# Number table of the one-hot comparisons in PSUM, one bank for the dense sums, last slot keys among the first sparse groups

**Profile.** How to read it: one execution, slowest core, us unless ns; L and a number is a source line. 1 busy time by engine, 2 the same in 40 slices (tenths; PEclk the granted TensorE clock), 3 DMA queues, 4 the chain that set the end, 5 groups by cost and what they waited for, 6 DMA issues and landing times.

```text
span 1120.9 us, 23055 instructions
## 1 busy us (share of the span) xinstructions
PE 980.2 (87%) x8257; PEld 637.1 (57%) x8257; DVE 834.2 (74%) x2678; ACT 637.5 (57%) x1217; POOL 847.9 (76%) x811
## 2 busy tenths in 40 slices
PE   5778888888888888988989989999999999999983
PEld 2246555555555555655656656666566666666652
DVE  8735676597776788667867878778877888878554
ACT  4663234554664476456746666566656676766633
POOL 7767777877777777777877777777777777777772
PEclk8785889899999999999999999999999999999997
DMA  8887123233333333333333333333333333333342
GB/s 251 226 255 238 50 57 85 65 103 93 84 85 91 89 98 88 85 89 83 96 93 90 98 90 104 89 90 96 101 88 96 93 96 95 101 93 92 100 114 59
DMA packets 95859, 117.37 MB, mean 105 GB/s; under 512 B 20092, under 2 KB 81400, under 8 KB 95737
## 3 DMA queue, kind: packets, MB, share of 16 engines
q0 software_dynamic: 36800, 76.33, 25.4%
q1 hardware_dynamic: 57080, 37.80, 11.7%
q10 hardware_dynamic: 1856, 1.68, 0.6%
HBM read 99.74 MB, written 16.00 MB: 103 GB/s over the span
## 4 chain that ended last, share of the span: by engine, by line
PE 50%; POOL 15%; DMA 10%; ACT 8%; issue 8%; DVE 7%; DVEq 0%; POOLq 0%; ACTq 0%
PE psf L1009 22%; POOL xg L521 15%; PE psb L995 9%; DMA xg<-x_split,idx 7%; PE pAB L952 4%; PE psg L977 4%; ACT mem L1118 4%; PE pAB L938 4%; DMA xg<-in_x,idx 2%; PE pAB L955 2%; PE psg L973 2%; PE psg L982 1%; DVE ohk L580 1%; ACT L1105 1%; DVE ohk L776 1%
## 5 line engine op out<-in xcount | busy, mean ns | idle before, releaser
L521 POOL DMA_INDIRECT xg<-x_split,idx x680 | 720.1, 1059 | 207.3 <-issue 177.4
L1009 PE MATMUL psf<-mem 128*128 128x384 bf16 x2548 | 572.2, 331 | 15.1 <-ACT mem L1118 15.0
L1118 ACT CAST mem<-psb 128x432 f16<-128x432 f32 x832 | 400.1, 524 | 315.4 <-PE psb L995 313.7
L995 PE MATMUL psb<-ohk,ohl 128*128 128x108 bf16 (+3 forms) x1801 | 388.7, 261 | 17.1 <-ACT mem L1118 12.3
L776 DVE TENSOR_TENSOR ohk<-iota,prm 128x392 bf16<-128x392 f16 (+3 forms) x842 | 311.3, 410 | 76.5 <-PE psb L995 74.4
L1009 PEld LDWEIGHTS psf<-mem 128*128 128x128 f16 x2548 | 216.1, 99 | 108.4 <-ACT mem L1118 22.0
L995 PEld LDWEIGHTS psb<-ohk,ohl 128*128 128x128 bf16 x1801 | 173.3, 100 | 154.6 <-ACT mem L1118 29.1
L784 DVE TENSOR_TENSOR ohl<-iota,prm 128x512 bf16<-128x512 f16 x421 | 175.5, 417 | 0.0
L807 DVE TENSOR_TENSOR mem<-mem,psg 128x112 f32 (+10 forms) x192 | 56.7, 296 | 133.1 <-PE psg L982 119.5
L977 PE MATMUL psg<-ohs,xg 128*128 128x56 bf16 (+9 forms) x2040 | 107.2, 196 | 49.7 <-DMA xg<-x_split,idx 45.5
L977 PEld LDWEIGHTS psg<-ohs,xg 128*128 128x128 bf16 x2040 | 90.4, 97 | 74.1 <-DMA xg<-x_split,idx 53.5
(11 more groups left out here) (126 smaller groups left out, 757.0 us busy)
## 6 DMA issues: line engine op xcount, KB each, us to landing
xg<-x_split,idx POOLq DMA_INDIRECT x680
x_split<-mem SPq DMA_DIRECT2D x24, 384.0 KB
xb<-in_xT SPq DMA_DIRECT2D x49, 128.0 KB
arena<-in_xN SPq DMA_DIRECT2D x49, 128.0 KB
arena<-in_x SPq DMA_DIRECT2D x24, 256.0 KB, 6.6
out<-spill SPq DMA_DIRECT2D x18, 128.0 KB
out<-arena SPq DMA_DIRECT2D x17, 128.0 KB
out<-arena SPq DMA_DIRECT2D x112, 8.0 KB
```

The costliest lines, as they stand in the source:

```text
L521: pool.indirect_dma_start(out=xg[:, p % RING, :] if split else xg32(p % RING), out_offset=None, in_=x_d if split else x, in_offset=bass.In ...
L995: ins = pe.matmul(psb[:, bank % NB, held * HC:(held + m) * HC], ohl[:, e % KB, :], ohk[:, e % KB, d * HC:(d + m) * HC], start=(k == 0), st ...
L1009: pe.matmul(psf[:, q % 2, 0:3 * H], Bb[q % 2][0:kk, HT + h, :], xs[0:kk, h, :, :].rearrange("p c f -> p (c f)"), start=(h == 0), stop=(h = ...
L1118: act.copy(Bb[q % 2][:, :, n:n + MOST], psb[:, bank % NB, 0:MOST * HC].rearrange("p (d h) -> p h d", h=HC)).then_inc(S["s_eb"], 1)
```

**Old kernel.**

- median of 3 runs: 1119.0 us (1114.2 to 1120.01)
- profiled execution, its own time: 1122.97 us, span 1120.9 us
- PE busy: 980.2 us (87%)
- DVE busy: 834.2 us (74%)
- ACT busy: 637.5 us (57%)
- POOL busy: 847.9 us (76%)
- PE busy, 500 to 700 and 700 to 900 us: 185.01 and 187.59 of 200 us
- PE busy, 75 to 300 us: 189.31 of 225 us
- one gather from x_split, shortest, median, longest: 942, 948, 3629 ns
- chain that ended last: PE 50%, POOL 15%, DMA 10%, ACT 8%, issue 8%, DVE 7%

**Reference program.**

```python
src_h = h[src] @ W_msg.T + b_msg
msg = src_h + edge_embed[clip(edge_type, 0, 8)]
messages = segment_sum(msg, dst, num_segments=12500)
gi = messages @ W_ih.T + b_ih
gh = h @ W_hh.T + b_hh
r = sigmoid(i_r + h_r); z = sigmoid(i_z + h_z)
n = tanh(i_n + r * h_n)
h_new = (1 - z) * n + z * h
out = layernorm(x + h_new)
```

**Patch.**

- The numbers 0, 1, 2, ... as f16, which every one-hot comparison reads as its first or second input, are copied once from SBUF (`iota`) into a PSUM bank of their own (`table_bank`) and read from there (`count_up`).
- That bank is taken from `psf`, which had two and now has one. So the first F of a block waits for the copy (C) of the block before, where it waited for that of the block before that. In the list, S, T and C of a block move to shares 0.02, 0.06 and 0.10 of the next block, and that block's F items start at 0.17. The split of x cycles through three banks, not four.
- The third piece of slot keys is worked out just after the list has begun, and the turns beyond the first two come with sparse groups 1 and 2. On VectorE, the tables of groups 1 and 2 are made ahead of everything else.

```diff
--- before.py
+++ after.py
@@ -42,6 +42,7 @@
 MARGIN = 100.0
 PARTS = 49
 XU = 4
+XB = 3
 UNITS = -(-HI // XU)
 PRE = UNITS + 2
 LEAD = 4
@@ -54,9 +55,11 @@
 SHIFT = 5
 TURN_AT = (15, 18)
 SUM_AT = 21
+TURNS_AT = (1, 2)
 XS = 3 * HI * H // 2
 BW = HC * FB // 2
-TURNED = (4, 9, 16)
+SETTLED = (0.02, 0.06, 0.10)
+CLEAR = 0.17
 
 F32 = mybir.dt.float32
 BF16 = mybir.dt.bfloat16
@@ -148,12 +151,15 @@
         parts = [("F", q - 1, f) for f in range(PARTS)] if q else []
         dve = sum(0.33 + 0.026 * DS[u[1]][1] for u in own)
         pe = sum(0.03 + 0.045 * DS[u[1]][1] for u in own) + 0.35 * len(parts)
+        free = CLEAR if late else 0.0
         mixed = sorted([((k + 0.5) / len(own), u) for k, u in enumerate(own)] +
-                       [((k + 0.5) / PARTS, u) for k, u in enumerate(parts)])
+                       [(free + (1 - free) * (k + 0.5) / PARTS, u) for k, u in enumerate(parts)] +
+                       [(at, u) for at, (_, u) in zip(SETTLED, late)])
         span = max(dve / 0.67, pe / 0.70)
-        spots = (0,) + TURNED + (len(mixed),)
-        for k in range(4):
-            units += [(span / len(mixed), u) for _, u in mixed[spots[k]:spots[k + 1]]] + late[k:k + 1]
+        last = 0.0
+        for at, u in mixed:
+            units.append((span * (at - last), u))
+            last = at
         late = []
         if q:
             late = [(0.0, (kind, q - 1)) for kind in "STC"]
@@ -206,6 +212,10 @@
         top = place(min(E, T0 * P + 512 * (g + 1)))
         assert top + MARGIN < clear - W
         chunks = [[("G", g)]]
+        if g == 0:
+            items.append(("keys", len(PIECES) - 1))
+        if g in TURNS_AT:
+            chunks.append([("turn", len(TURN_AT) + TURNS_AT.index(g))])
         if g == READY:
             chunks.append([("weights",)])
         if not units and late is None and not first:
@@ -378,10 +388,13 @@
         g_d = nc.dram_tensor("g_scratch", (2 * GP,), F32, kind="Internal").ap()
 
         psb = pb("psb", [P, NB, 512])
-        psf = pb("psf", [P, 2, 512])
+        psf = pb("psf", [P, 512])
+        table_bank = pb("table_bank", [P, 512])
         psg = pb("psg", [P, 512])
         pAB = pb("pAB", [P, 2, 512])
-        xbank = [pAB[:, 0, :], pAB[:, 1, :], psf[:, 0, :], psf[:, 1, :]]
+        xbank = [pAB[:, 0, :], pAB[:, 1, :], psf[:, :]]
+        numbers_words = table_bank[:, 0:MOST * HC // 2]
+        count_up = numbers_words.bitcast(F16)
         g2 = psg[:, 0:2 * W].rearrange("p (a w) -> p a w", a=2)
         g2s = psg[:, 0:2 * P].rearrange("p (a w) -> p a w", a=2)
 
@@ -572,6 +585,8 @@
             more(v.memset(one[:, :], 1.0))
             more(v.memset(eps[:, :], EPS))
             more(v.memset(psg[:, :], 0.0))
+            v.wait_ge(S["s_io"], 1)
+            more(v.tensor_copy(numbers_words, iota[:, :].bitcast(F32)))
             v.wait_ge(S["s_dc"], 16)
             v.wait_ge(S["s_tab"], 16)
             settle()
@@ -665,8 +680,6 @@
             link(v.tensor_reduce(vi[:, 3:4], psg[0:1, 2 * P:2 * P + J + 2], AX, ALU.add))
             link(v.tensor_reduce(vi[:, 4:5], vi[:, 0:4], AX, ALU.add))
             v.tensor_scalar(flag[:, :], vi[:, 4:5], 100.0, None, ALU.min).then_inc(S["s_fl"], 1)
-            dense_keys(2)
-            v.wait_ge(S["s_io"], 1)
             v.wait_ge(S["s_z"], 8)
             v.wait_ge(S["s_fl"], 1)
             bad = read_flag(ET.DVE)
@@ -754,10 +767,10 @@
                         if g >= AHEAD:
                             v.wait_ge(S["s_grp"], g - AHEAD + 1)
                         v.tensor_tensor(onehots(g)[0], rel[:, g, :].unsqueeze(2).to_broadcast([P, G, w]),
-                                        iota[:, 0:w].unsqueeze(1).to_broadcast([P, G, w]), ALU.is_equal)
+                                        count_up[:, 0:w].unsqueeze(1).to_broadcast([P, G, w]), ALU.is_equal)
                         v.tensor_tensor(tohb[:, b, 0:G * ND2].rearrange("p (g u t) -> p g u t", u=2, t=NT),
                                         typ[:, g * G:g * G + G].unsqueeze(2).unsqueeze(3).to_broadcast([P, G, 2, NT]),
-                                        iota[:, 0:NT].unsqueeze(1).unsqueeze(1).to_broadcast([P, G, 2, NT]),
+                                        count_up[:, 0:NT].unsqueeze(1).unsqueeze(1).to_broadcast([P, G, 2, NT]),
                                         ALU.is_equal).then_inc(S["s_oh"], 1)
                     elif it[0] == "B":
                         a = it[1]
@@ -769,7 +782,7 @@
                         k, m = len(group), max(DS[e][1] for e in group)
 
                         nodes = ohk[:, a % KB:a % KB + k, 0:m * HC].rearrange("p k (d c) -> p k d c", c=HC)
-                        numbers = iota[:, 0:m * HC].rearrange("p (d c) -> p d c", c=HC)
+                        numbers = count_up[:, 0:m * HC].rearrange("p (d c) -> p d c", c=HC)
 
                         def pairs(value, c0, c1):
                             w = (c1 - c0) // 2
@@ -783,7 +796,7 @@
                         pairs(sort, 0, HT)
                         v.tensor_tensor(
                             ohl[:, a % KB:a % KB + k, :].rearrange("p k (c t) -> p k c t", t=2),
-                            iota[:, 0:P].rearrange("p (c t) -> p c t", t=2).unsqueeze(1).to_broadcast([P, k, P // 2, 2]),
+                            count_up[:, 0:P].rearrange("p (c t) -> p c t", t=2).unsqueeze(1).to_broadcast([P, k, P // 2, 2]),
                             lo[:, a:a + k, :].unsqueeze(2).to_broadcast([P, k, P // 2, 2]),
                             ALU.is_equal).then_inc(S["s_ok"], 1)
 
@@ -816,20 +829,23 @@
                         v.wait_ge(S["s_fd"], q + 1)
                         if q:
                             v.wait_ge(S["s_tt"], q)
-                        v.tensor_reduce(added[:, :], psf[:, q % 2, 0:3 * H].rearrange("p (c f) -> p f c", c=3), AX, ALU.add
+                        v.tensor_reduce(added[:, :], psf[:, 0:3 * H].rearrange("p (c f) -> p f c", c=3), AX, ALU.add
                                         ).then_inc(S["s_sc"], 1)
+                    elif it[0] == "keys":
+                        dense_keys(it[1])
                     elif it[0] == "weights":
                         weights()
                     elif it[0] in STAGES or it[0] == "zero":
                         final(*it, False, BEFORE[(it[0], it[1])] if it[0] == "cn" else seen)
 
-                ahead = {None: [("G", 0)]}
+                ahead = {}
                 for kind, back in (("G", AHEAD - 1), ("B", KB // OB - 1)):
                     own = [it for it in ITEMS if it[0] == kind and (kind == "G" or it[1] % OB == 0)]
                     for a, it in enumerate(own):
-                        if it != ("G", 0):
-                            ahead.setdefault((own[a - back] if kind == "B" else ("GA", own[a - back][1])) if a >= back
-                                             else ("G", 0), []).append(it)
+                        if kind == "G":
+                            ahead.setdefault(("GA", own[a - back][1]) if a >= back else None, []).append(it)
+                        else:
+                            ahead.setdefault(own[a - back] if a >= back else ("G", 0), []).append(it)
                 for it in ahead[None]:
                     prepare(it)
                 for it in ITEMS:
@@ -841,8 +857,8 @@
                 settle()
                 for done in ("s_p1", "s_p2", "s_xe", "s_xl"):
                     v.wait_ge(S[done], UNITS)
-                v.wait_ge(S["s_prm"], len(PIECES))
-                v.wait_ge(S["s_te"], 3 * len(TURNS))
+                v.wait_ge(S["s_prm"], len(PIECES) - 1)
+                v.wait_ge(S["s_te"], 3 * len(TURN_AT))
                 link(v.memset(mem[:, 0:2 * ACC], 0.0))
                 v.wait_ge(S["s_st"], 16)
                 link(v.tensor_scalar(slow_typ, slow_tI, 0.0, float(NT - 1), ALU.max, ALU.min))
@@ -878,18 +894,18 @@
                     h0, h1 = unit(t)
                     m = (h1 - h0) * H
                     pe.wait_ge(s_xd[t % 4], 16 * (t // 4 + 1) + (16 if h1 == HI else 0))
-                    if t >= 4:
-                        pe.wait_ge(S["s_xl"], t - 3)
-                    pe.matmul(xbank[t % 4][:, 0:m], ident[:, :], x1[:, t % 4, 0:m], start=True, stop=True,
+                    if t >= XB:
+                        pe.wait_ge(S["s_xl"], t - XB + 1)
+                    pe.matmul(xbank[t % XB][:, 0:m], ident[:, :], x1[:, t % 4, 0:m], start=True, stop=True,
                               skip_group_check=True)
                     pe.wait_ge(S["s_xc"], t + 1)
-                    pe.matmul(xbank[t % 4][:, 0:m], nid[:, :], xs[:, h0:h1, 0, :], start=False,
+                    pe.matmul(xbank[t % XB][:, 0:m], nid[:, :], xs[:, h0:h1, 0, :], start=False,
                               stop=True, skip_group_check=True).then_inc(S["s_p1"], 1)
                 if 1 <= t <= UNITS:
                     h0, h1 = unit(t - 1)
                     m = (h1 - h0) * H
                     pe.wait_ge(S["s_xe"], t)
```

(29 more changed lines are left out.)

**Predicted.** Bound, where most of the change acts, by TensorE (93% busy from 500 to 900 us) and GpSimd's gather chain, close together. 1119 - 7 (keys, turns) - 20 - 20 (faster gathers) + 13 (single bank) = 1085 us, range 1055 to 1120.

**After the run.** New time over old: 0.9459, so faster.

The changed kernel takes 1057.45 us (median of 8 runs, 1055.72 to 1061.02) against 1119.03 us for the kernel before in 8 runs: ratio 0.9459, 95% interval 0.9439 to 0.9479. The profiled execution has a span of 1053.7 us against 1120.9 us.

The account below looks back on a forecast made before the run.

Parts of the forecast that it names:

- stretched gathers: Row gathers on GpSimd, mean 1059 ns against median 948 ns: about 75 us over 680, taken as contention with VectorE's two-SBUF-input comparisons.
- faster gathers: Gathers back at their median: about 20 us gained from 75 to 300 us, and 20 us later.
- the single bank: Dense sums: each of 26 blocks waits for its predecessor's reduce, turn and copy, 0.5 us each, costing 13 us.
- The earlier start: Ahead of the first group: last slot keys and turns leave the path, gaining 7 us.
- Comparisons keep their pace from PSUM: VectorE's one-hot comparisons: packed 16-bit pace, 0.52 ns per element, expected to hold with the number table in PSUM.
- strongest way to the other side: VectorE comparisons drop to one element per cycle from PSUM: 330 us on top of 834, end at about 1280 us.
- the rest hidden: Later stretch: of 45.5 us of matmul waits for gathered rows, what exceeds 20 us hides behind TensorE's own work.
- The earlier term: From 75 to 300 us, where gathers lead the chain: about 20 of 36 us of idle TensorE given back.
- The later term: After the 75 to 300 us stretch: 20 of the 45.5 us that matmuls waited for gathered rows go.

**Why the prediction was right, and where its sum was off.**

The forecast was 1085 us in a range of 1055 to 1120 us, with 0.70 for faster. The way held, and so did the cause, stretched gathers. The gain was 61.6 us where 34 us was forecast, and the time lies only 2.5 us inside the lower end of the range. Two terms were off, both to the same side: faster gathers were worth 57.3 us where 20 + 20 us was counted, and the single bank, set at 13 us, showed no cost. The earlier start gave 2 to 3 us less than the 7 us counted.

**The main cause.** VectorE's one-hot comparisons read two inputs from SBUF and held up the row gathers that GpSimd issues. With the number table in PSUM a gather takes 951 ns in the mean instead of 1059 ns. With the numbers read from SBUF again and all else of the change kept, the kernel took 1114.75 us against 1057.45 us: 57.3 of the 61.6 us, with gathers back at 1057 ns. The Trainium skill (SBUF — State Buffer, section "Who interferes with whom") says that a VectorE instruction with two SBUF inputs contends with a GpSimd instruction that reads SBUF. With that rule the trace agrees: the longest gather fell from 3629 to 1192 ns when one input moved, and in the kernel after 19 of the 22 gathers above 1000 ns begin under the three VectorE lines that still have two SBUF inputs and do not read the number table. One gather of 3.63 us in the kernel before outlasted nine VectorE instructions that followed each other, one of them with a single SBUF input, so the wait of one gather is not bounded by one instruction; whether it was held up all that time or again and again is not shown.

**Comparisons keep their pace from PSUM: right.** The prediction took the 0.52 ns per element over from SBUF, though VectorE had no 16-bit PSUM input in the trace before, so this was a guess that an f32 row could not settle. Measured: 962 ns for 1568 elements against 964 ns. Its strongest way to the other side, half that pace and 1280 us, did not occur. (Its terms, 834 + 330 us, give 1164 us of VectorE's busy time; for the 116 us from there to 1280 us it names no row.) The Trainium skill (VectorE: DVE Perf Modes) says two things that bear on it: in "Why PSUM operands drop a tier" that a PSUM operand still allows the packed mode of 16-bit types, and in the tier table that `tensor_tensor` with any PSUM operand runs at one element per cycle. For an f16 input from PSUM the measurement agrees with the first and not with the table.

**How much of the faster gathers reaches the end: the step that failed.** The prediction took TensorE, busy 93% of the middle of the kernel, to set the pace there with the gathers close behind, so it counted 20 of the 45.5 us that matmuls waited for rows and 20 us of the stretch from 75 to 300 us, and called the rest hidden. The earlier term held: the first matmuls on gathered rows start 7.3 us earlier than before, and the 177th gather of the kernel starts at 267.93 us instead of 294.66 us, 26.7 us earlier, so that 19.4 us were gained between. The later term failed: the last gather starts 74.1 us earlier, another 47.4 us, of which the longer end after it takes back 6.9 us. In fact GpSimd's chain set the pace of the kernel before there too. Each of the 680 gathers took 1059 ns after a mean of 305 ns idle (207.3 us over 680), a fixed gap: also where the wait is put down to TensorE, which had to free a tile for 98 of them, the longest was 0.3 us, in the waits of the kernel before:

```profile
POOL xg L521 <- issue: 197.8, 649, 0.3
...
POOL xg L521 <- PE psg L977: 29.9, 98, 0.3
```

Busy and idle time together are 720.1 + 207.3 = 927.4 us, the whole stretch from the start of the first to the start of the last of them (926.1 us) and the last one itself. So all of the 73.6 us of stretching had to come back, until something else set the pace. After the change the same waits read:

```profile
POOL xg L534 <- issue: 196.8, 646, 0.3
...
POOL xg L534 <- PE psg L991: 45.6, 101, 2.5
```

Now GpSimd at times waits up to 2.5 us for TensorE to free a tile. The same view of two stretches of the kernel after, first 157 to 830 us, then 830 to 1054 us, shows when:

```profile
POOL xg L534 <- PE psg L991: 21.0, 69, 0.3
```

```profile
POOL xg L534 <- PE psg L991: 24.6, 32, 2.5
```

Up to 830 us the gathers still set the pace, as no wait is above the gap of 0.3 us; only after that does TensorE hold them up. That took back 222.0 - 207.3 = 14.7 us of the 73.6, and 58.8 us are left between the first and the last gather. Of the 200 us from 500 us on TensorE is busy 192.07 us, where it was busy 185.01 us: 93% had not been its ceiling.

**The last keys and turns off the way to the first group: right in kind.** 7 us were counted. The first sparse group's matmuls start at 68.14 us, where it was 75.40 us, but the turns now stand between the next groups. With keys and turns put back ahead of the list the changed kernel took 1062.49 against 1057.45 us, 5.0 us more; the kernel before with late keys, late turns and early tables took 1114.82 us against 1118.71 us.

**One bank for the dense sums: the price of 13 us was wrong.** Half a microsecond was set for each of 26 blocks. With the late keys and the numbers in SBUF in both, the kernel with one bank and the new places of the sums' steps took 1114.75 us and that with two banks and the old places 1114.82 us. The waits are there, in the kernel after (who waited for the copy of the finished sums):

```profile
L1144 ACT COPY arena<-psf x26: 249/250/254, 170.1 to 1014.9; 128x128 f32<-128x128 f32 x26
...
  PE psf L1023: 12.7, 12
```

But all idle time ahead of these matmuls is 12.7 us after and was 15.1 us before, then on ScalarE's copies of the counts. What one bank costs where TensorE sets the pace, as at the end of the kernel after, was not measured: the number table takes its bank from the dense sums, and no run has both.

**What to carry to other kernels.**

Where GpSimd issues indirect DMAs one after another while VectorE runs two-input instructions from SBUF, compare the gathers' mean with their median: a mean well above it is time that may be had by putting a constant input in PSUM. Here the longest comparisons were worth most for their busy time: 77 of the 106 ns for 312 of 617 us. To learn who sets the pace, multiply count by duration plus fixed gap and compare it with the stretch, rather than the busy shares of engines: the chain on GpSimd showed 76% busy and was the limit, TensorE showed 87% and was not.

**What the runs showed of the hardware.**

- A 16-bit comparison with one input in PSUM and one in SBUF runs as fast as with both in SBUF: 962 against 964 ns for 1568 elements, 412 against 417 ns for 512.
- In the kernel before, an indirect DMA issued by GpSimd takes 942 to 948 ns in half of the cases, and up to 3.63 us under VectorE instructions with two SBUF inputs; that one lasted as long as an unbroken row of nine instructions, eight of them of this kind.
- It is not the tile that is read: with the number table in PSUM 19 of the 22 gathers above 1000 ns begin under f32 operations with two other SBUF inputs, and none of 379 under a comparison from PSUM.
- The stretch adds up over kinds of comparisons (11, 15 and 77 ns against 106 ns for all) but is not in proportion to their busy time (129, 175 and 312 us).
- The granted clock of TensorE was higher where TensorE stopped less: the mean of its two levels (1.2 and 2.4 GHz, 1.00 is the upper) was 0.86 from 75 to 300 us before, with 189.31 us busy, and 0.91 after, with 201.16 us. Over the span it was 0.947 before and 0.967 after in the profiled executions, 0.951 to 0.965 and 0.962 to 0.970 in the others. TensorE's busy time fell by 25.8 us with the same 8257 matmuls; with the numbers back in SBUF it was 972.5 us. How much of the gain the clock carries was not separated.
